# Column attention: output product in 64x64 tiles, z and gate in plain fp32 from two row halves

## The edit

The output product runs in 64x64 tiles: the two halves of its contraction go to two banks (the free parts of banks 7 and 6), and VectorE adds both to x. It is issued right after the scores, in a group's first slot at the head of it, and the scores of that slot come behind mix. z and gate are plain fp32: `xz` holds x once per row half, and one product from the upper 64 rows and one from the lower 64 rows fill the two banks of `proj` as a pair; so z, gate and v each fill two banks at a time. There are no low parts of x or of the weights. ScalarE copies the turned x once, to `xz`; GpSimd copies it from there to `xt`, whose last row is ones. The order of the uses of `proj` is new.

```diff
-USES = ["split", "z0", "z1", "z2", "z3", "v0", "v1", "gate0", "gate1"]
-
-SLOT_USES = [[[("v0", 0), ("v1", 0)], [], [("gate0", 0)]], [[], [("gate1", 0)], [("split", 1)]],
-             [[], [], [("z0", 1), ("z1", 1)]], [[], [("z2", 1), ("z3", 1)], []]]
+USES = ["split", "z0", "z1", "z2", "z3", "gate0", "gate1", "v0", "v1"]
+Z_HEADS = [0, 2, 1, 3]
+
+SLOT_USES = [[[], [("gate0", 0), ("gate1", 0)], []], [[("v0", 0), ("v1", 0)], [], [("split", 1)]],
+             [[], [("z0", 1), ("z1", 1)], []], [[], [("z2", 1), ("z3", 1)], []]]
...
-        PROJ, TURN, BACK, OUT = bank[0:2], bank[4], bank[7][:, 0:2 * P], bank[7][:, 2 * P:4 * P]
+        PROJ, TURN, BACK, OUT = bank[0:2], bank[4], bank[7][:, 0:2 * P], [bank[7][:, 2 * P:4 * P], bank[6][:, 2 * P:4 * P]]
...
-            def layer_norm(it, n):
+            def row_of_ones(it, n, steps):
+                g = GPI * it + n
+                pool.wait_ge(norm_step, steps)
+                pool.wait_ge(emptied[place("split", n)], through("split", it, n))
+                pool.nop(nofuse=True)
+                for half in range(2):
+                    rows = slice(half * C, half * C + LAST)
+                    if half == 1:
+                        pool.wait_ge(xt_ready, 2 * g + 1)
+                        pool.nop(nofuse=True)
+                    nc.gpsimd.tensor_copy(xt[rows, n % 2, :], xz[rows, :]).then_inc(xt_ready, 1)
+
+            def layer_norm(it, n, tiles_of_x=None):
...
                 nc.gpsimd.tensor_tensor(sq[:], xn[:], xn[:], op=ALU.mult).then_inc(norm_step, 1)
+                if tiles_of_x:
+                    row_of_ones(*tiles_of_x, p + 4)
+                    pool.wait_ge(xt_ready, 2 * (g - 1) + 2)
                 pool.wait_ge(norm_stat, d + 4)
                 nc.gpsimd.tensor_tensor(ln_rstd[:], ln_var[:], minus_half[:], op=ALU.pow).then_inc(norm_step, 1)
...
             def empty(u, it, n):
 
                 src, b, g, done = proj_bank(u, it, n), n % 2, GPI * it + n, emptied[place(u, n)]
                 act.wait_ge(filled[place(u, n)], through(u, it, n))
                 if u == "split":
-                    nc.scalar.activation(xsplit[:], src[:], ACT.Copy).then_inc(hi_ready, 1)
-
-                    if isinstance(it, int) and it == 0:
+                    if isinstance(it, int) and it == 0 and n == 0:
+                        nc.scalar.activation(xz[:], src[:], ACT.Copy).then_inc(xz_ready, 1)
                         act.wait_ge(xt_set, 1)
-                    for r in range(2):
-                        rows = slice(r * C, r * C + LAST)
-                        if r == 1:
-                            act.wait_ge(split_ready, g + 1)
-                        copied = nc.scalar.activation(xt[rows, b, :], src[rows, :], ACT.Copy)
-                    copied.then_inc(done, 1)
+                        for half in range(2):
+                            rows = slice(half * C, half * C + LAST)
+                            copied = nc.scalar.activation(xt[rows, b, :], src[rows, :], ACT.Copy)
+                        copied.then_inc(xt_ready, 2)
+                        act.wait_ge(xt_ready, 2)
+                        nc.scalar.activation(warm[:], zero_col[:], ACT.Copy).then_inc(done, 1)
+                    else:
+                        act.wait_ge(xt_ready, 2 * g)
+                        nc.scalar.activation(xz[:], src[:], ACT.Copy).then_inc(done, 1)
                 elif u[0] == "z":
-                    nc.scalar.activation(z_sb[:, b, int(u[1]), :], src[:], ACT.Copy).then_inc(done, 1)
+                    nc.scalar.activation(z_sb[:, b, Z_HEADS[int(u[1])], :], src[:], ACT.Copy).then_inc(done, 1)
...
                 nc.vector.tensor_scalar(ln_var[:], ln_ssq[:], 1.0 / C, LN_EPS, ALU.mult, ALU.add).then_inc(norm_stat, 1)
 
-            def split_lo(it, n):
-
-                dve.wait_ge(hi_ready, GPI * it + n + 1)
-                nc.vector.tensor_tensor(xsplit[C:P, :], proj_bank("split", it, n)[C:P, :], xsplit[C:P, :].bitcast(F32),
-                                        op=ALU.subtract).then_inc(split_ready, 1)
-
             def add_to_x(n):
                 dve.wait_ge(projected, TPG * (n + 1))
                 dve.wait_ge(norm_step, NORM_STEPS * (n + 1))
                 y = x_sb[:, bass.ds(n * TPG, TPG), :].rearrange("p t c -> p (t c)")
-                nc.vector.tensor_tensor(y, OUT[:, 0:TPG * C], y, op=ALU.add).then_inc(y_ready, 1)
+                nc.vector.tensor_tensor(y, OUT[1], y, op=ALU.add).then_inc(y_half, 1)
+                dve.wait_ge(y_half, n + 1)
+                nc.vector.tensor_tensor(y, OUT[0], y, op=ALU.add).then_inc(y_ready, 1)
 
             def iteration(it, first, last):
                 for k in range(TPI + (DRAIN if last else 0)):
...
                     if summed(k, first) is not None and k == TPI + DRAIN - 1:
                         add_to_x(GPI * it + summed(k, first))
 
-            def keep_products_lo():
-                for i in range(4):
-                    dve.wait_ge(wz_hi, i + 1)
-                    nc.vector.tensor_tensor(
-                        wz[:, 1, :].rearrange("p (f i c) -> p f i c", f=2, i=4)[:, :, i, :],
-                        PRODUCT_BANKS[i][:, 0:2 * C].rearrange("p (f c) -> p f c", f=2),
...
             def fill(u, it, n):
 
-                dst, before = proj_bank(u, it, n), through(u, it, n) - 1
-                if u == "v1":
+                if u in ("z1", "z3", "gate1", "v1"):
                     return
-                if positive(before) and dst in PROJ:
-                    pe.wait_ge(emptied[place(u, n)], before)
+                at_start = isinstance(it, int) and it == 0 and n == 0
+                both = [u] if u == "split" else [u, u[:-1] + str(int(u[-1]) + 1)]
+                for part in both:
+                    before = through(part, it, n) - 1
+                    if positive(before) and not (at_start and u[0] == "z"):
+                        pe.wait_ge(emptied[place(part, n)], before)
                 if u == "split":
                     pe.wait_ge(norm_step, NORM_STEPS * (GPI * it + n) + 7)
                     for t in range(TPG):
-                        done = nc.tensor.transpose(dst[:, t * P:t * P + P],
+                        done = nc.tensor.transpose(PROJ[place(u, n)][:, t * P:t * P + P],
                                                    xn_twice[:, t, :, :].rearrange("p n c -> p (n c)"), ident[:])
-                elif u[0] == "z":
-                    hp = int(u[1])
-                    if hp == 0:
-                        if isinstance(it, int) and it == 0 and n == 0:
-                            pe.wait_ge(wz_lo, 5)
-                        pe.wait_ge(split_ready, GPI * it + n + 1)
-                    for part in range(2):
-                        done = nc.tensor.matmul(dst[:], wz[:, part, hp * P:hp * P + P], xsplit[:],
-                                                start=(part == 0), stop=(part == 1))
-                elif u == "v0":
-                    if isinstance(it, int) and it == 0 and n == 0:
-                        pe.wait_ge(w_lo, 1)
-                    pe.wait_ge(emptied[place("v1", n)], through("v1", it, n) - 1)
+                    done.then_inc(filled[place(u, n)], 1)
+                elif u[0] == "v":
+                    if at_start:
+                        pe.wait_ge(w_kept, 2)
+                    pe.wait_ge(xt_ready, 2 * (GPI * it + n + 1))
                     pe.nop(nofuse=True)
                     for t in range(TPG):
                         for r in range(2):
                                                         xt[rows, n % 2, c:c + S], wv_sb[rows, h2, :], start=True, stop=True)
                             if t == TPG - 1:
                                 done.then_inc(filled[place(f"v{r}", n)], 1)
-                    return
                 else:
-                    h2 = int(u[4])
-                    for part in range(2):
-                        done = nc.tensor.matmul(dst[:], wg_sb[:, part, h2, :], xsplit[:],
-                                                start=(part == 0), stop=(part == 1))
-                done.then_inc(filled[place(u, n)], 1)
+                    if at_start:
+                        pe.wait_ge(wz_ready if u[0] == "z" else w_kept, 1 if u[0] == "z" else 2)
+                    if at_start:
+                        pe.wait_ge(xz_ready, 1)
+                    pe.nop(nofuse=True)
+                    for half, part in enumerate(both):
+                        rows = slice(half * C, half * C + C)
+                        hp = Z_HEADS[int(part[-1])]
+                        weights = wz[rows, hp * P:hp * P + P] if u[0] == "z" else wg_sb[rows, half, :]
+                        nc.tensor.matmul(proj_bank(part, it, n)[:], weights, xz[rows, :],
+                                         start=True, stop=True).then_inc(filled[place(part, n)], 1)
...
-                    if k < TPI:
+                    def score():
+
                         b = (k // TPG) % 2
                         if i == 0:
```

(96 more changed lines are left out.)

## The computation

```python
def reference(x, mask, ln_g, ln_b, wq, wk, wv, wg, bg, wo, bo):
    def attention(msa_act, ...):
        H, AC = 8, 32
        x = swapaxes(msa_act, -2, -3)                # 96 columns of 64 tokens
        bias = (1e9 * (swapaxes(mask, -1, -2) - 1.0))[..., :, None, None, :]
        x = layernorm(x) * ln_g + ln_b
        gate = sigmoid((x @ wg + bg).reshape(*shp, H, AC))
        q = (x @ wq).reshape(*shp, H, AC) / sqrt(AC)
        k = (x @ wk).reshape(*shp, H, AC)
        v = (x @ wv).reshape(*shp, H, AC)
        w = softmax(einsum('brshc,brthc->brhst', q, k) + bias, axis=-1)
        out = einsum('brhst,brthc->brshc', w, v) * gate
        out = out.reshape(*shp, H * AC) @ wo + bo
        return swapaxes(out, -2, -3)
    return x + attention(group_norm(x, groups=32), ...)   # x: (1, 64, 96, 64) fp32
```

## Where the time went without the edit

| what | value |
|---|---|
| median of 3 runs | 203.44 us (203.22 to 203.50) |
| the profiled execution, its span | 203.26 us, 201.3 us |
| TensorE (PE), its weight loads (PEld) | 183.0 us (91%), 135.1 us (67%) |
| VectorE (DVE), ScalarE (ACT), GpSimd (POOL) | 146.5 us (73%), 100.8 us (50%), 69.5 us (35%) |
| granted TensorE clock, mean | 0.971 |
| chain that ended last | PE 79%, ACT 7%, issue 5%, DVE 4%, POOL 3% |
| one group of four tiles in the middle | 13.93 us (first scores at 98.78 us and at 112.71 us) |
| idle of PE before z products, from `xsplit` on VectorE | 1.2 us in all, at the start |

### Profiler output for the unedited kernel

The page is one execution under the profiler, slowest core; times in us unless marked ns, Lnnn a source line. Parts: engine busy times, 40 slices in busy tenths (PEclk is TensorE's granted clock), DMA queues, the critical chain, the costliest instruction groups (busy, mean ns, idle before and its releaser), DMA issues.

```text
span 201.3 us, 8199 instructions
## 1 busy us (share of the span) xinstructions
PE 183.0 (91%) x3277; PEld 135.1 (67%) x3278; DVE 146.5 (73%) x353; ACT 100.8 (50%) x188; POOL 69.5 (35%) x106
## 2 busy tenths in 40 slices
PE   7779868999999899998999998999989999999872
PEld 2556446687777777676877777776868778776651
DVE  3467567779779779597697797696896987776841
ACT  0212346648366565556474574655574655745210
POOL 8412366712804614425228037145253250000000
PEclk9995799999999999999999999999999999999995
DMA  5910000000100100100100001001001000010011
GB/s 142 237 10 3 2 0 3 0 3 3 30 2 3 29 5 0 26 0 0 26 0 16 14 0 26 0 0 26 0 0 26 0 11 18 0 29 3 3 26 26
DMA packets 3777, 3.78 MB, mean 19 GB/s; under 512 B 1440, under 2 KB 3232, under 8 KB 3760
## 3 DMA queue, kind: packets, MB, share of 16 engines
q1 hardware_dynamic: 3088, 2.69, 5.8%
q10 hardware_dynamic: 640, 0.81, 1.7%
q0 software_dynamic: 32, 0.03, 0.1%
HBM read 1.96 MB, written 1.57 MB: 18 GB/s over the span
## 4 chain that ended last, share of the span: by engine, by line
PE 79%; ACT 7%; issue 5%; DVE 4%; POOL 3%; ACTq 0%; POOLq 0%; DVEq 0%
PE scores L712 14%; PE mix L731 12%; PE back_and_out L748 9%; PE proj L669 9%; PE back_and_out L758 9%; PE turned_scores L770 8%; PE proj L689 6%; PE proj L681 5%; ACT z_sb L368 5%; PE proj L660 3%; DVE gn_stats L417 2%; POOL group_avg L270 2%; PE mix L589 1%; ACT probsT L392 1%; PE scores L638 1%
## 5 line engine op out<-in xcount | busy, mean ns | idle before, releaser
L471 DVE TENSOR_REDUCE row_max<-scores 128x8 f32<-128x512 f32 x48 | 33.2, 692 | 28.8 <-PE scores L712 28.8
L731 PEld LDWEIGHTS mix<-v_sb,probsT 64*64 64x64 f32 x1536 | 29.8, 134 | 12.1 <-issue 9.3
L712 PE MATMUL scores<-z_sb,xt 64*64 64x256 f32 x384 | 31.8, 401 | 6.0 <-ACT z_sb L368 5.1
L478 DVE TENSOR_TENSOR shifts<-scores,row_max 128x512 f32<-128x512 f32 x48 | 33.2, 692 | 2.0
L731 PE MATMUL mix<-v_sb,probsT 64*64 64x33 f32 x1536 | 31.0, 219 | 2.1 <-ACT probsT L392 2.1
L392 ACT ACTIVATE probsT<-turned_scores 128x512 f32<-128x512 f32 x48 | 28.6, 597 | 7.9 <-PE turned_scores L770 6.9
L368 ACT ACTIVATE z_sb<-proj 128x512 f32<-128x512 f32 x45 | 24.4, 596 | 16.0 <-PE proj L669 16.0
L669 PE MATMUL proj<-xsplit,wz 128*128 128x512 f32 x90 | 28.3, 429 | 1.2 <-DVE xsplit L454 1.2
L770 PE MATMUL turned_scores<-ident,shifts 128*128 128x128 f32 x192 | 28.8, 273 | 0.0
L770 PEld LDWEIGHTS turned_scores<-ident,shifts 128*128 128x128 f32 x192 | 23.1, 140 | 3.1
L378 ACT ACTIVATE gate<-proj,half_bg 128x512 f32<-128x512 f32 x24 | 16.5, 686 | 17.4 <-PE proj L689 17.4
(11 more groups left out here) (119 smaller groups left out, 228.1 us busy)
## 6 DMA issues: line engine op xcount, KB each, us to landing
out_y<-x_sb SPq DMA_DIRECT2D x24, 64.0 KB, 2.0
x_sb<-in_x ACTq DMA_DIRECT2D x2, 256.0 KB, 4.6
x_sb<-in_x SPq DMA_DIRECT2D x2, 256.0 KB, 5.7
x_sb<-in_x SPq DMA_DIRECT2D x2, 128.0 KB, 6.4
x_sb<-in_x ACTq DMA_DIRECT2D x2, 128.0 KB, 6.7
wqk_in<-in_L_conv_wq SPq DMA_DIRECT2D x1, 64.0 KB, 6.7
wqk_in<-in_L_conv_wk SPq DMA_DIRECT2D x1, 64.0 KB, 6.8
w_in<-in_L_conv_wv SPq DMA_DIRECT2D x1, 64.0 KB, 6.5
```

What stands on the lines that cost most here:

```text
L471: nc.vector.reduce_max(row_max[:, k % 2, :].rearrange("p (h q) -> p h q", h=2), by_head, axis=AXIS.X).then_inc(max_ready, 1)
L478: nc.vector.tensor_tensor(shifts[:, k % 2, :, :, :].rearrange("p q h t -> p h q t"), by_head, row_max[:, k % 2, :].rearrange("p (h q) -> p ...
L712: done = nc.tensor.matmul(scores[r * S:r * S + S, h2, 0:HP * S].rearrange("p (q t) -> p q t", q=HP), xt[rows, b, c:c + S], z_sb[rows, b, : ...
L731: done = nc.tensor.matmul(mix[r * S:r * S + S, h2, q * VW:q * VW + VW], probsT[rows, kn % 2, q, r * S:r * S + S], v_sb[rows, b, r, t, q, : ...
```

## On the chip

The kernel now needs 8.9% more time.

| | before | after |
|---|---|---|
| median | 203.47 us (203.22 to 204.36) | 221.55 us (220.30 to 223.54) |
| ratio after to before | | 1.089, 95% interval 1.080 to 1.098 |
| profiled execution, its span | 203.26 us, 201.3 us | 221.57 us, 219.8 us |
| TensorE, VectorE, ScalarE busy | 183.0, 146.5, 100.8 us | 189.9, 144.2, 88.2 us |
| one group in the steady state | 13.97 us | 15.68 us |

The account below looks back on a forecast made before the run. TensorE, busy 91% of the span, was taken as the bound. 203.4 less 2.3 (0.2 us a group over 11.5 groups), less 2.2 at the start, plus 0.4 at the end, gave 199.3 us, range 195.0 to 205.5.

Parts of the forecast that it names:

- The head of a group: At a group's start, mix was to wait 0.7 us for evictions and exponential, replacing TensorE's earlier wait for z evictions.
- the old wait: About 0.7 us a group of TensorE waiting for ScalarE to evict the last two z banks before a group's first scores.
- the second addition: VectorE's extra addition to x, counted as 0.4 us at the end of the kernel.
- TensorE's own work: TensorE's gains and losses in a group, from tilings, fp32 pairs and z waits, were to net 0.6 us saved.
- a wait of 0.2 us a group for the parts of x: The z products in each group were to lose their wait for x's parts, saving 0.2 us.
- The exponential behind the pairs: Two evictions (1.09 us) and the exponential (0.60 us) before mix: waits of 0.1 us after first z pair, 0.3 after gates.
- The array costs: TensorE times by tiling: an fp32 pair 1.04 us with a change of tiling, the output product 0.24 us without one.
- the named way to a loss: Row halves of a 512-column pair run partly in sequence: 0.45 us more a pair, about 215 us; chance of slower 0.22.
- The start: At the kernel's start, the waits for the low parts of weights and x go, saving 2.2 us.
- The output product: Beside scores and mix, without its own change of tiling, it was to take 0.24 instead of 0.38 us: 0.56 a group.

## Looking back

### Why the prediction was wrong

The change made the kernel slower by 8.9% (221.55 against 203.47 us; interval 8.0 to 9.8%), where 199.3 us was forecast. The main cause is the order in which TensorE's work now stands, not the new arithmetic, and it has two parts.

- *The output product ahead of the scores.* At the head of each group the output product is now issued ahead of mix and of the group's first scores, and it cannot start before VectorE has gated a tile and added twice to x. TensorE stood idle 1.57 us there, 13.9 us in 11 groups; before, it waited 5.1 us in 11 groups for the last z eviction. With these scores alone put first again, the kernel was 4.7% slower than before instead of 8.9% (212.6 us).
- *The fills ahead of the turns.* All z and gate fills now stand ahead of both turns. The last z pair of a group, 1.06 us, stands ahead of the turn that the gating waits for, and ScalarE, which has the two evictions ahead of the exponential in its order, does the exponential late. With the gate pair and the first z pair alone put behind the turns, the kernel was 5.7% slower than before (213.4 us).

With both moves together, and all of the new arithmetic kept, it took 207.0 us and was 2.2% slower than before. These 2.2% were not taken apart.

Point by point:

- *The head of a group: the step that failed.* The forecast booked 0.7 us of waiting for the exponential there, "in place of the old wait", so nothing on balance. It did not ask what the output product itself waits for. That product opens a group's sum, so it waits until both additions of the group before are done, and it now stood ahead of mix and of the scores: 1.57 us of idle time, where the old wait was 0.46 us by the trace and not 0.7 us. Around the head two tiles took 8.76 us, from mix to mix, against 7.32 us before. One addition moved out of the way gave 214.4 us. The forecast counted the second addition once, at the end (0.4 us; the end grew by 0.6 us), where it sat on the path of every group.
- *TensorE's own work: a gain that did not come.* It was to fall by 0.6 us a group and cover the waits. Between 60 and 174 us TensorE was busy 110.0 us before and 102.3 us after, which by the group times is 13.5 and 14.1 us a group: 0.6 us more instead (the stretch at the lower clock is part of it). With both orders undone it was 106.4 us, or 13.6 us a group, still no less than before. One part of the 0.6 us had nothing behind it: the z products were to lose a wait of 0.2 us a group for the parts of x, but between 60 and 190 us the kernel before has no such wait. Why the rest did not come is open.
- *The exponential behind the pairs.* The forecast had the right objects: two evictions, 1.09 us, and the exponential, 0.60 us, between a pair and the next mix, against 1.6 us of TensorE work. It booked 0.1 us after the first z pair and 0.3 us after the gates. Moving these two pairs gave 0.38 us a group back, so the size was about right; the error was to count on the other gains to cover it. It is that small only with the output product ahead of mix. In the kernel with only the pairs new, and the old output product behind mix, TensorE waited 12.6 us in 26 places for the exponential, and the time was 221.8 us; moving the same two pairs there gave 212.0 us.
- *The array costs.* A pair of fp32 banks was forecast at 1.04 us with its change of tiling; it took 1.06 us, and the named way to a loss, row halves that run one after the other, did not happen. The output product was forecast at 0.24 us; it took 0.23 us in the flow and 0.38 us after a stop of TensorE. The Trainium skill, "TensorEngine Tiling (Array Packing)", Key Properties, has tiles that work in parallel and a change of the tiling mode that drains the engine; the trace agrees on the first (1.06 us for two 512-column fp32 products) and fits the second (0.38 us for the old output product in another tiling than mix, 0.23 us for the new one in the same).
- *The start.* 2.2 us were to be saved, 0.5 us were lost in the profiled execution. The waits for the low parts are gone, but three products that only keep TensorE busy stand on the chain instead. The granted clock between 20 and 24 us was 0.50 of full speed (it was 0.70 before), and they took 1.28 us. In the run with the two fill pairs moved behind the turns, whose start is the same code, the clock there was 0.95, the same three products took 0.65 us, and the first maximum came 2.9 us sooner. At about the same clock, 0.70 in the kernel before and 0.72 in the run with all pairs between the two turns, the first maximum came at 28.0 and 27.2 us. So about 0.8 us of the 2.2 us is there, and the clock of the execution moves more than that.
- *The output product.* Changed alone in the kernel before it gave 207.5 us, slower by 2.7%, with the group's first scores behind it. In the changed kernel it is a gain once those scores stand first: 4.7% slower than the kernel before with it, 9.7% with the old one behind mix. The forecast had it as a gain; what it missed was its place.

### What to carry to other kernels

Before a product is moved to the head of a stage, list everything that must be done before its destination may be written again, and put ahead of it whatever does not need that: here the scores did not, and putting them first took back 4.2 of 8.9 points. When two kinds of work share an engine that takes them in program order, count a moved fill up to the last consumer behind it: here two evictions went ahead of an exponential. And an experiment that undoes two things at once can hide a gain: undoing the head order and the output product together showed nothing (9.7% slower), while undoing the head order alone halved the loss. Both orders undone took back 6.7 of 8.9 points, some 13.6 of 18 us.

### What the hardware showed besides

A stop of TensorE costs a little more than its idle time. In the kernel before, in the flow, mix starts at 99.19 us, 0.18 us before the row of the scores ahead of it ends (98.71 + 0.66 us), and lasts 0.62 us. After a stop (121.78 us in the kernel with only the pairs new, behind 0.63 us of idle time) it lasts 0.67 us and overlaps nothing. That is about 0.2 us a stop, as far as the modelled ends of the products can be trusted. A chain of waits, which counts each piece from the end of the one before, shows the same as 0.44 and 0.67 us. The start of the same code differed by up to 2.9 us between profiled executions (first maximum at 25.6 and 28.5 us), by the clock granted between 20 and 24 us:

```profile
20.00:24.00 4.00, 4.00 (x12) 2.07 (x12) 2.12 (x10) 0.39 (x2) 1.66 (x3) 0.50 0.00 0
```

```profile
20.00:24.00 4.00, 3.91 (x19) 1.69 (x16) 2.37 (x9) 2.46 (x5) 2.06 (x3) 0.95 0.00 0
```

These are the busy times of TensorE, its weight loads, VectorE, ScalarE and GpSimd in that stretch, then the granted clock: the changed kernel, and the one with its gate pair and first z pair behind the turns. TensorE had been busy 3.67 and 4.00 of the 4 us before, at 0.50 and 0.62.
